# Q's moves from GpSimd's queue, and the gate chain of the first feed-forward stage one chunk earlier

**Trace summary.** The page is one execution under the profiler, slowest core; times in us unless marked ns, Lnnn a source line. Parts: engine busy times, 40 slices in busy tenths (PEclk is TensorE's granted clock), DMA queues, the critical chain, the costliest instruction groups (busy, mean ns, idle before and its releaser), DMA issues. The chain is left out here.

```text
span 3415.5 us, 69558 instructions
## 1 busy us (share of the span) xinstructions
PE 2817.4 (82%) x25927; PEld 1902.6 (56%) x26046; DVE 1984.2 (58%) x4533; ACT 1653.9 (48%) x3032; POOL 942.6 (28%) x863
## 2 busy tenths in 40 slices
PE   5988675888869999999969999996139958999993
PEld 2554353455436666666635556664138945776772
DVE  4777554778655444443358887776714344555547
ACT  2777332666634444444427776665325523333331
POOL 5441005666100000000043334340440043443413
PEclk8999897899979999999979999998569978999995
DMA  3221002111025000000011211110323334323301
GB/s 112 74 74 54 13 1 76 64 61 64 31 65 162 1 1 1 1 1 1 1 58 62 66 55 44 46 49 12 137 97 92 94 97 85 79 68 78 75 20 49
DMA packets 195461, 189.86 MB, mean 56 GB/s; under 512 B 25968, under 2 KB 173696, under 8 KB 194976
## 3 DMA queue, kind: packets, MB, share of 16 engines
q1 hardware_dynamic: 188992, 168.62, 16.7%
q0 software_dynamic: 6144, 16.79, 1.5%
HBM read 67.09 MB, written 41.42 MB: 32 GB/s over the span
## 5 line engine op out<-in xcount | busy, mean ns | idle before, releaser
L1541 DVE TENSOR_TENSOR f1H<-f1HF,f1H 128x512 bf16<-128x512 f32 x256 | 176.6, 692 | 398.2 <-ACT f1H L1386 398.2
L1341 PE MATMUL ps<-f1w,f1H 128*128 128x256 bf16 x3072 | 378.5, 273 | 0.0
L1319 PE MATMUL ps<-f1xT,f1w 128*128 128x512 bf16 x1448 | 358.7, 383 | 11.9 <-ACT f1H L1386 5.9
L1341 PEld LDWEIGHTS ps<-f1w,f1H 128*128 128x128 bf16 x3072 | 301.5, 98 | 90.4 <-issue 1.1
L1383 ACT ACTIVATE f1HF<-ps 128x512 f32<-128x512 f32 x256 | 152.8, 597 | 333.9 <-PE ps L1319 333.8
L732 ACT ACTIVATE a2PT<-ps 128x512 f32<-128x512 f32 (+1 forms) x512 | 255.6, 543 | 56.0 <-PE ps L570 34.3
L1319 PEld LDWEIGHTS ps<-f1xT,f1w 128*128 128x128 bf16 x1536 | 148.1, 98 | 150.6 <-issue 16.4
L547 PE MATMUL ps<-a2KS,a2QS 49*128 49x256 bf16 (+1 forms) x1024 | 172.8, 262 | 44.5 <-DVE a2NM L849 19.6
L849 DVE TENSOR_REDUCE a1NM<-ps 128x2 f32<-128x512 f32 x256 | 165.5, 685 | 53.3 <-PE ps L547 53.1
L849 DVE TENSOR_REDUCE a0NM<-ps 128x2 f32<-128x512 f32 x256 | 165.4, 685 | 47.4 <-PE ps L547 47.4
L849 DVE TENSOR_REDUCE a2NM<-ps 128x2 f32<-128x512 f32 x256 | 165.6, 685 | 26.1 <-PE ps L547 24.6
(11 more groups left out here) (508 smaller groups left out, 6802.0 us busy)
## 6 DMA issues: line engine op xcount, KB each, us to landing
a2KS<-a2KH SPq DMA_DIRECT2D x192, 64.0 KB
a2QS<-a2QH SPq DMA_DIRECT2D x192, 64.0 KB
a4KS<-a4KH SPq DMA_DIRECT2D x96, 128.0 KB
a4QS<-a4QH SPq DMA_DIRECT2D x96, 128.0 KB
slots<-zeros SPq DMA_DIRECT2D x1, 9984.0 KB, 32.0
f2XS<-slots SPq DMA_DIRECT2D x39, 256.0 KB
results<-f2XS SPq DMA_DIRECT2D x39, 256.0 KB, 2.1
f1WF<-in_f_w SPq DMA_DIRECT2D x32, 256.0 KB, 2.7
```

Of the source, the lines that this page charges most:

```text
L1319: m = nc.tensor.matmul(ps[:, (u * NCH + i) % 2, :], w1[:, x, kt, i * P:i * P + P], xT[:, half, y, kt, :], start=(j == 0), stop=(j == len(t ...
L1341: m = nc.tensor.matmul(out, H[:, (u * NCH + i) % HR, x, t * P:t * P + P], w2[:, y, i, :], start=first, stop=(f == YC - 1 and j == 2 and no ...
L1541: nc.vector.tensor_tensor(H[:, (u * NCH + i) % HR, 1, :], HF[:, (u * NCH + i) % 2, :], H[:, (u * NCH + i) % HR, 0, :], SUB).then_inc(S["h_ ...
```

**Old kernel.**

- time, median of 3: 3414.13 us (3412.98 to 3415.45)
- the profiled execution: 3417.49 us, span 3415.5 us
- PE busy: 2817.4 us (82%)
- DVE busy: 1984.2 us (58%)
- ACT busy: 1653.9 us (48%)
- POOL busy: 942.6 us (28%)
- f0, 360 to 520 us: PE busy 116.37 of 160 us, granted clock 0.86
- a1, 600 to 900 us: PE busy 256.65 of 300 us, granted clock 0.94
- q1 (hardware) queue: 188992 packets, 168.62 MB
- q0 (software) queue: 6144 packets, 16.79 MB

**Task.**

```python
x = x + _L0_xattn_ref(_layernorm(x), ctx, ctx, ...)      # a0: 16 heads of 16, relu on q, k, v
x = x + _L0_ffn_ref(_layernorm(x), ...)                  # f0: 8 experts of 64, top 1
x = x + _L1_xattn_ref(_layernorm(x), ctx, mask, ...)     # a1: 16 heads of 16, key mask
x = x + _L1_ffn_ref(_layernorm(x), ...)                  # f1: 4 experts of 1024, top 4 of 16
x = x + _L2_xattn_ref(_layernorm(x), ctx, ...)           # a2: 16 heads of 16
x = x + _L2_ffn_ref(_layernorm(x), ...)                  # a3: causal attention, then f2: 8 experts, top 2
x = x + _L3_xattn_ref(_layernorm(x), ctx, ...)           # a4: 8 heads of 64
x = x + _L3_ffn_ref(x, ...)                              # q8: fp8 quantised linear

def _L0_ffn_ref(x, Wg, ln_scale, ln_bias, W1, b1, W2, b2):
    logits = xt @ Wg.T
    top1 = jnp.argmax(logits, axis=-1)
    ...
    for each expert e:
        h = gelu((xhat * s_e + b_e) @ w1 + bb1)
        y = y + (top1 == e)[:, None] * (h @ w2 + bb2)
```

**Patch.** In all attention layers Q's six moves of each unit are issued from GpSimd's program, at the place in the plan where Q is projected, with the same waits; K's stay with SyncE. The semaphore of Q's moves starts from zero, so ScalarE skips its wait on it in the first unit. In f0 both transposes of the next unit come in the first chunk, routing and gate in the second, the selection's transposes in the fourth; statistics and normalisation of the unit after next stay in the third and fourth. In f0's gate four multiplications by a triangle of ones become one. The other feed-forward stages keep their order.

```diff
+        def move(queue, u, name):
+            T, src = (QS, QH) if name == "q" else (KS, KH)
...
+                        queue.dma_start(T[row:row + 16, u % RING, 0, :, :],
+                                     src[64 * j:64 * j + 64, part, :, :]).then_inc(mv, 16)
...
-                    elif name in ("q", "k") and i == NB - 1:
+                    elif name == "k" and i == NB - 1:
...
-                        move(u, name)
+                        move(sp, u, name)
...
+                    elif name == "q" and i == NB - 1:
+
+                        pool.wait_ge(S["q_hi"].sem, S["q_hi"].at(u, NB))
+                        pool.wait_ge(S["q_lo"].sem, S["q_lo"].at(u, NB))
+                        pool.wait_ge(S["st_ps"].sem, S["st_ps"].at(u - RING, NH))
+                        if u == 0:
+                            pool.wait_ge(S["const_ready"].sem, S["const_ready"].at(0, 4))
+                        move(nc.gpsimd, u, "q")
...
-                        act.wait_ge(moved.sem, moved.at(u - 1, moved.per))
+                        if u:
+                            act.wait_ge(moved.sem, moved.at(u - 1, moved.per))
...
         def early(u, k):
-            k = k if paired else k // 2
+            if paired:
+                if u + 1 < UNITS:
+                    yield from ((("xT", u + 1, 0), ("xT", u + 1, 1)), (("route", u + 1, 0), ("gate", u + 1, 0)),
+                                (), (("sel", u + 1, 0),))[k]
+                if u + 2 < UNITS and k >= 2:
+                    yield ("stats" if k == 2 else "apply", u + 2, 0)
+                return
+            k = k // 2
...
-                    for t in range(UT):
-                        v = nc.vector.tensor_tensor(EQ[:, t], EQ[:, t], g["tri"][:, 0:NE, 0:E], MUL)
-                    link(v)
+                    if NE == E:
+                        lower = g["tri"][:, 0:NE, 0:E]
+                        link(nc.vector.tensor_tensor(EQ[:], EQ[:], lower.rearrange("p (one n) e -> p one n e", one=1
+                                                                                 ).to_broadcast([P, UT, NE, E]), MUL))
...
-        every = list(S.values())
+        every = [s for n, s in S.items() if n != "q_moved"]
+        S["q_moved"].base = 0
```

More of the change, by code:

```diff
@@ L282, in attention @@
         S["const_ready"].begin(4)
+        def move(queue, u, name):
+            T, src = (QS, QH) if name == "q" else (KS, KH)
+            mv = S[name + "_moved"].sem
+            parts = (0, 1, 0) if name == "q" else (0, 0, 1)
+            for r, part in enumerate(parts):
+                for j in range(2):
+                    if wide:
+                        row, chunk = (64 * r, 0) if r < 2 else (0, 1)
+                        queue.dma_start(T[row:row + 64, u % RING, chunk, j:NH:2, :],
+                                     src[64 * j:64 * j + 64, part, :, :]).then_inc(mv, 16)
+                    else:
+                        row = 64 * j + 16 * r
+                        queue.dma_start(T[row:row + 16, u % RING, 0, :, :],
+                                     src[64 * j:64 * j + 64, part, :, :]).then_inc(mv, 16)
         with nc.Block() as block:
@@ L296, in load_ctx @@
                     sp.dma_start(CX[:, u % 2], src).then_inc(S["ctx_in%d" % (u % 2)].sem, 16)
[L298 to L311, removed]
                 def load_weights(p):
@@ L371, in _ @@
                             sp.wait_ge(S["const_ready"].sem, S["const_ready"].at(0, 4))
-                        move(u, name)
-                        if mask and name == "k":
+                        move(sp, u, name)
+                        if mask:
                             sp.wait_ge(S["mask_row"].sem, S["mask_row"].at(u, 1))
@@ L1103, in early @@
                     yield ("apply", u + 2, 0)
-                if u + 1 < UNITS and paired:
-                    yield ("sel", u + 1, 0)
         made = [("stats", 0, 0), ("apply", 0, 0), ("gates", 0, 0)]
@@ L1437, in gate @@
                     link(nc.vector.tensor_tensor(EQ[:], every, own, ALU.is_equal))
-                    for t in range(UT):
-                        v = nc.vector.tensor_tensor(EQ[:, t], EQ[:, t], g["tri"][:, 0:NE, 0:E], MUL)
-                    link(v)
+                    if NE == E:
+                        lower = g["tri"][:, 0:NE, 0:E]
+                        link(nc.vector.tensor_tensor(EQ[:], EQ[:], lower.rearrange("p (one n) e -> p one n e", one=1
+                                                                                 ).to_broadcast([P, UT, NE, E]), MUL))
+                    else:
+                        for t in range(UT):
+                            v = nc.vector.tensor_tensor(EQ[:, t], EQ[:, t], g["tri"][:, 0:NE, 0:E], MUL)
+                        link(v)
                     link(nc.vector.tensor_tensor(CMP[:], CMP[:], EQ[:], ADD))
```

**After the run.** Change in run time: -1.6%.

The changed kernel took 3360.61 us, median of four runs (3356.44 to 3364.06), against 3414.79 us for the kernel before, measured with it: a ratio of 0.9842, 95% interval 0.9826 to 0.9858. That is 54 us less. The forecast was 3396 us, with a range from 3355 to 3455.

The account below looks back on a forecast made before the run. TensorE was taken to set the pace in the first feed-forward stage and to wait for Q's moves in attention; 25 to 30 us gained against 0 to 27 lost, likeliest 10, gave 3396 us, range 3355 to 3455.

Parts of the forecast that it names:

- feed-forward term: First feed-forward stage: gate chain one chunk earlier covers TensorE's selection wait and slow matmuls; 25 to 30 us gained in sum.
- wait before the routing: First feed-forward stage: this 1.72 us wait goes, but the second transpose's wait for its bank costs about the same.
- single multiplication: Gate of the first feed-forward stage: the single masked multiply saves some tenths of a microsecond per unit.
- price of a plain move on GpSimd: Attention, Q's moves: 1.0 to 1.15 us each in all, set beside indirect transfers of 0.96 us and 0.30 us between.
- attention term: Attention, TensorE's waits for Q: stay or grow by up to 0.6 us a unit; 0 to 27 us lost, likeliest 10.
- best case: Whole kernel: 30 us gained in the first feed-forward stage and nothing lost in attention.
- break-even: Attention: GpSimd, starting 1.4 us sooner against SyncE's 4.91 us for six moves, breaks even at about 1.05 us per move.
- bad case: Attention: moves cost 1.26 us, Q lands 1.3 to 1.6 us later in 46 units, 60 to 74 us lost; about 3455 us.

**Why the prediction was wrong in size, and right in direction.**

**The main cause.** The change gained 54 us in two parts that add up within their intervals: the earlier gate chain in the first feed-forward stage alone gained about 23 us (ratio 0.9932), Q's moves from GpSimd alone about 28 us (ratio 0.9917). The second gain comes from Q's moves going out sooner after K's. In the mean over the units of a layer but its first, the issue of Q's last move ended 6.0 us after K's first move began in the first attention layer, where it was 8.3 us, and 7.1 us in the masked one, where it was 9.6 us. Of these 2.2 to 2.4 us, 1.3 to 1.5 us are an earlier start and 0.9 us a shorter issue. With GpSimd made to wait until SyncE had issued K's moves, the last move went out only 0.2 to 0.4 us sooner than before, and the kernel took 3389.94 us, no better than the 3387.33 us without any of Q's moves on GpSimd. So without the earlier start no gain is seen; what the shorter issue would give at SyncE's old start was not tried, since the wait put Q's start 0.6 to 0.7 us later than it had been.

**The feed-forward term was met.** The forecast was 25 to 30 us gained there; the stage went from 151.7 to 127.1 us, 24.6 us less, just under its lower end. Every unit but the first lost its wait for the gate's selection (21.1 us in eight waits became 4.3 us in one) and the slow matmuls behind it (six took 2.55 us, then 1.46 us). The wait before the routing went too, and a wait of about 1.5 us before the second transpose came in its place, as priced. TensorE's busy time in the stage fell from 121.4 to 114.9 us and its granted clock rose from 0.91 to 0.96; the other 18 us are idle time. The single multiplication is off the path: the selection is ready about 2 us before TensorE asks for it.

**The step that failed is the price of a plain move on GpSimd.** The prediction took 1.0 to 1.15 us, from the indirect transfers in the trace (0.96 us and 0.30 us between two). A plain move of 64 KB took 0.52 us, the next one right behind it. So the attention term, put at a loss of 0 to 27 us, likeliest 10, was a gain: 11.6 us in the first attention layer and 21.8 us in the masked one by the trace, about 28 us by the timed runs. The feed-forward term was met, so nearly all of the miss lies in this one. The forecast of a faster kernel rested on the feed-forward term alone; the attention term had the wrong sign. And that 3360.61 us lies inside the stated range is luck: the best case that the prediction added up, 30 us gained and nothing lost, is 3384 us.

**The break-even was thought of rightly, but too leniently.** It was put at 1.05 us per move, from an earlier start of 1.4 us, which was met (1.3 us in the first attention layer), and from one unit in which SyncE took 4.91 us for six moves. The mean over that layer's units is 4.0 us, which puts the break-even at about 0.9 us. With each move cut into two of 0.59 us, 1.17 us per whole move, the kernel took 3506.55 us, 98 us more than before and far above the 3455 us that the prediction gave for its bad case. That bad case counted 46 units, a number that the trace doesn't give (TensorE waited for Q 39 times before); with late moves the 32 units of the two layers that share one pipeline all wait, which cost 70 us there alone (606.4 to 676.1 us). The half moves also carry their bytes in shorter runs, so this time doesn't give the price of a whole move.

**What the gain in attention is made of.** The prediction priced only TensorE's waits there, and left out the slow matmuls behind them that it had counted in the feed-forward stage. In the masked layer the wait for Q fell by 21.7 us (39.4 to 17.7), but 7.8 us came back as waits for VectorE's reduction (14.5 to 22.3). The same matmuls kept TensorE busy for 10.0 us less (303.1 to 293.1), at a granted clock of 0.95 where it was 0.92. So nearly half of that layer's 21.8 us is shorter matmuls. In the first attention layer it is 6.2 us of 11.6 (268.24 to 262.08), at 0.96 where it was 0.93.

**Why the gain is smaller than the earlier issue.** Q's last move is issued 2.2 us sooner in a unit of the first attention layer, yet the layer gained only about 0.8 us per unit (11.6 us in 15). One limit is the wait that there was: apart from the longest, 19 us in twelve units. Part was lost to overlap: in the median a move landed 3.6 us after its issue when it ran beside K's moves and the next context's load, and 2.6 us when it ran behind K's, from either queue. In the masked layer, which gained more, the two are 2.9 and 2.5 us. How much of that is K's moves and how much the context's load wasn't tried apart; the load alone doesn't explain it, since it was issued just ahead of Q's moves in the run with Q behind K's too. The Trainium skill, page "DMA: Bandwidth & Descriptors", section "Issuing engines are not separate DMA queues", says that transfers from all engines run on the same 16 DMA engines, and that issuing from several saves only the sequencer's time. The runs agree: what was saved is time of issue in front of Q's last move, and the landing got longer. The section calls that time usually small; here the six issues took SyncE 4.0 us in the mean, longer than the 2.6 us in which one move landed, and TensorE waited for them.

**Why the other attention layers gained nothing.** In the kernel before TensorE hardly waited for Q in them (14.5 and 15.2 us in all, of which one wait each made up 7.2 and 8.8), so an earlier Q ends almost no wait. The two that share a pipeline took 606.4 us before and 609.1 us in the run with the moves on SyncE, against 609.7 us with the moves on GpSimd. The last layer took 506.2 and 498.2 us with the moves on SyncE, 505.9 and 506.7 us on GpSimd; with 8 us between two kernels that issue these moves alike, nothing smaller can be read there.

**What to carry to other kernels.**

When one queue issues two groups of small moves back to back and an engine waits for the second group, look at when its data are ready and at what the queue is doing then: giving the second group a queue of its own can take part of the first group's issue time off the path, as long as the new queue's engine is free at that moment, and up to the wait that there is. Price a move by a row of the same kind; here an indirect transfer was no stand-in for a plain one (0.96 and 0.52 us). Take the mean over many units, and not one unit, for the old price. And look at the landing time after the change: in the first attention layer here, moves that overlapped landed 1.0 us later.

**What the runs showed of the hardware.**

A plain move of 64 KB inside SBUF was issued by GpSimd in 0.52 us and by SyncE in 0.6 to 0.8 us, and in the first attention layer it landed 2.6 us after its issue from either when it was issued behind K's moves. The Trainium skill, page "DMA: Bandwidth & Descriptors", section "SWDGE vs HWDGE vs iDMA", calls the setup of the hardware path, which SyncE's DMAs take, the faster one; for these moves the issue was shorter on GpSimd and the landing equal, so no such gain of SyncE's path shows. The 128 KB moves of the last attention layer took GpSimd 0.62 us each. Cut in half, the 64 KB moves became no cheaper: 0.59 us each in a row of twelve.
